# Adding the adapter product in PSUM and normalising on ScalarE, in a two-layer routed kernel

### What does this kernel compute?

```python
x = x + _L0_ffn_ref(_L0_cond_ref(x, itok_B_0_63, L0_cond_W, L0_cond_b), ...)   # three matrices, tanh
x = x + _L1_ffn_ref(_L1_cond_ref(x, itok_B_0_8, ...), router_w, router_b, expert_weights)

def _L1_cond_ref(hidden_states, language_ids, W1, b1, W2, b2, gamma, beta):
    h = jnp.einsum('bsh,bha->bsa', hidden_states, W1[language_ids]) + b1[language_ids][:, None, :]
    h = jax.nn.relu(h)
    adapted = jnp.einsum('bsa,bah->bsh', h, W2[language_ids]) + b2[language_ids][:, None, :]
    x = hidden_states + adapted
    mean = jnp.mean(x, axis=-1, keepdims=True)
    var = jnp.mean(jnp.square(x - mean), axis=-1, keepdims=True)
    normed = (x - mean) * jax.lax.rsqrt(var + LN_EPS)
    return normed * gamma[language_ids][:, None, :] + beta[language_ids][:, None, :]
```

### What does the change do?

The turned x1 rows stay in the bank, and bias and adapter product accumulate onto them, so z = x1 + adapted stands in PSUM; ScalarE still copies x1 to SBUF for the residual between the two. VectorE takes the statistics from the bank. A new VectorE stage `nb` computes -mean * rstd, and a new ScalarE stage `zs` writes z * rstd - mean * rstd to SBUF, tile by tile. `gb` now puts gamma of two tiles into one bank and beta of two tiles into the other, and VectorE multiplies and adds over 512 columns. The list of stages is new throughout; its first lines are shown.

```diff
 ORDER = """
-prepare | combine1 | ohc 0 | h0 0 0 | h0 0 1 | ldx 0 | ad 0 0 | combine2 | ldw 0 | ohc 1 | ad 0 1 | ld_rest
-ad 0 2 | ohl 0 | h0T 0 | ad 0 3 | select | x1T 0 | x1 0 | aT 0 | we 0 | h0 1 0 | z 0 | h0 1 1 | ad 1 0 | gb 0 0
-h0T 1 | ldx 1 | ad 1 1 | ad 1 2 | ohl 1 | gb 0 1 | ld2 0 | ad 1 3 | gb 0 2 | x1T 1 | ltri | gb 0 3 | ohc 2
...
+prepare | ldx 0 | ad 0 0 | ad 0 1 | ohc 0 | combine1 | ohc 1 | h0 0 0 | select | ohc 2 | h0 0 1 | ldw 0
+ld_rest | ldw 1 | ldx 1 | ld2 0 | ad 0 2 | combine2 | h0T 0 | ad 0 3 | x1T 0 | ohl 0 | ld_we | aT 0 | x1 0 | z 0
+we 0 | zs 0 | h0 1 0 | nb 0 | h0 1 1 | ohc 3 | ad 1 0 | gb 0 0 | ad 1 1 | gb 0 1 | gb 0 2 | gb 0 3 | ad 1 2
...
 # TensorE, x1
-                            last = tr(col[half][:, (t % 2) * D + k * P:(t % 2) * D + (k + 1) * P],
-                                      x1T[:, k, tile_of(t)], ident)
+                            last = mm(col[half][:, (t % 2) * D + k * P:(t % 2) * D + (k + 1) * P],
+                                      x1T[:, k, tile_of(t)], ident, start=(t % 2 == 0 and k == 0), stop=False,
+                                      is_transpose=True, skip_group_check=True)
 # TensorE, z
-                        mm(here, flat(oh_lang[g % 2][:, PAIR * t:PAIR * (t + 1), :]), tabs[:, 0:D], start=True,
-                           stop=False)
-                        last = mm(here, aT[:, t, :], w2_sb[g % 2][:, t, :], start=False, stop=True)
+                        mm(here, flat(oh_lang[g % 2][:, PAIR * t:PAIR * (t + 1), :]), tabs[:, 0:D], start=False,
+                           stop=False, skip_group_check=True)
+                        last = mm(here, aT[:, t, :], w2_sb[g % 2][:, t, :], start=False, stop=True,
+                                  skip_group_check=True)
 # TensorE, gb
-            def gb_(g, t):
-                if t < 2:
-                    pe.wait_ge(dve_z, HALVES * g + t + 1)
+            def gb_(g, i):
+                half, beta = i // 2, i % 2
+                if half == 0:
+                    pe.wait_ge(act_zs, TILES * g + 2 * beta + 2)
+                elif beta:
+                    pe.wait_ge(dve_xn, HALVES * g + 1)
                 else:
-                    pe.wait_ge(dve_xn, TILES * g + t - 1)
-                mm(col[t % 2][:, :], flat(oh_lang[g % 2][:, PAIR * t:PAIR * (t + 1), :]), tabs[:, D:3 * D], start=True,
-                   stop=True).then_inc(mm_gb, 1)
+                    pe.wait_ge(dve_xc, HALVES * g + 1)
+                for t in (2 * half, 2 * half + 1):
+                    last = mm(col[beta][:, (t % 2) * D:(t % 2 + 1) * D],
+                              flat(oh_lang[g % 2][:, PAIR * t:PAIR * (t + 1), :]),
+                              tabs[:, (1 + beta) * D:(2 + beta) * D], start=True, stop=True)
+                last.then_inc(mm_gb, 1)
 # ScalarE, new
+            def scaled(g, t):
+                if t == 0:
+                    act.wait_ge(dve_nbias, g + 1)
+                    if g >= 2:
+                        act.wait_ge(mm_xnT, K2 * (g - 1))
+                        if g - 2 in SPARSE:
+                            act.wait_ge(scattered[g % 2], scatter_no(g - 2))
+                fn(xn[g % 2][:, t, :], col[t // 2][:, (t % 2) * D:(t % 2 + 1) * D], ACT.Identity, bias=nbias[:, t:t + 1],
+                   scale=rstd[:, t:t + 1]).then_inc(act_zs, 1)
+            def zs_(g):
+                for t in range(TILES):
+                    scaled(g, t)
 # VectorE, z
-                z = xn[g % 2]
-                if g >= 2:
-                    dve.wait_ge(mm_xnT, K2 * (g - 1))
-                    if g - 2 in SPARSE:
-                        dve.wait_ge(scattered[g % 2], scatter_no(g - 2))
-                for half in range(HALVES):
-                    dve.wait_ge(act_x1, HALVES * g + half + 1)
-                    dve.wait_ge(mm_z, HALVES * g + half + 1)
-                    tiles = slice(2 * half, 2 * half + 2)
-                    tt(flat(z[:, tiles, :]), col[half][:, :], flat(x1[:, g, tiles, :]), ALU.add).then_inc(dve_z, 1)
-                    dve.wait_ge(dve_z, HALVES * g + half + 1)
-                    for t in (2 * half, 2 * half + 1):
-                        nc.vector.bn_stats(stats[:, t, :], z[:, t, :]).then_inc(dve_stats, 1)
+                for t in range(TILES):
+                    dve.wait_ge(mm_z, HALVES * g + t // 2 + 1)
+                    nc.vector.bn_stats(stats[:, t, :], col[t // 2][:, (t % 2) * D:(t % 2 + 1) * D]).then_inc(dve_stats, 1)
...
 # VectorE, nb and gb
-            def gb_(g, t):
-                to = xn[g % 2][:, t, :]
-                dve.wait_ge(mm_gb, TILES * g + t + 1)
-                stt(to, to, mean[:, t:t + 1], col[t % 2][:, 0:D], ALU.subtract, ALU.mult).then_inc(dve_xc, 1)
+            def nb_(g):
+                if g > 0:
+                    dve.wait_ge(act_zs, TILES * g)
                 dve.wait_ge(pool_rstd, g + 1)
-                dve.wait_ge(dve_xc, TILES * g + t + 1)
-                stt(to, to, rstd[:, t:t + 1], col[t % 2][:, D:2 * D], ALU.mult, ALU.add).then_inc(dve_xn, 1)
+                stt(nbias[:, :], mean, -1.0, rstd[:, :], ALU.mult, ALU.mult).then_inc(dve_nbias, 1)
+            def gb_(g, i):
+                half, beta = i // 2, i % 2
+                to = flat(xn[g % 2][:, 2 * half:2 * half + 2, :])
+                dve.wait_ge(mm_gb, TILES * g + i + 1)
+                if beta:
+                    dve.wait_ge(dve_xc, HALVES * g + half + 1)
+                    tt(to, to, col[1][:, :], ALU.add).then_inc(dve_xn, 1)
+                else:
+                    dve.wait_ge(act_zs, TILES * g + 2 * half + 2)
+                    tt(to, to, col[0][:, :], ALU.mult).then_inc(dve_xc, 1)
```

More of the change, by code:

```diff
@@ L64 @@
 ORDER = """
-prepare | combine1 | ohc 0 | h0 0 0 | h0 0 1 | ldx 0 | ad 0 0 | combine2 | ldw 0 | ohc 1 | ad 0 1 | ld_rest
-ad 0 2 | ohl 0 | h0T 0 | ad 0 3 | select | x1T 0 | x1 0 | aT 0 | we 0 | h0 1 0 | z 0 | h0 1 1 | ad 1 0 | gb 0 0
-h0T 1 | ldx 1 | ad 1 1 | ad 1 2 | ohl 1 | gb 0 1 | ld2 0 | ad 1 3 | gb 0 2 | x1T 1 | ltri | gb 0 3 | ohc 2
-we 1 | ldw 1 | xnT 0 | we 2 | aT 1 | lgT 0 | split 0 | x1 1 | lg 0 | h0 2 0 | z 1 | ad 2 0 | gb 1 0 | ad 2 1
-h0 2 1 | gb 1 1 | y 0 0 | ld_we | ad 2 2 | exp 0 | h0T 2 | ad 2 3 | gb 1 2 | y 0 1 | gb 1 3 | ldx 2 | gate 0
@@ new lines @@
+ld_rest | ldw 1 | ldx 1 | ld2 0 | ad 0 2 | combine2 | h0T 0 | ad 0 3 | x1T 0 | ohl 0 | ld_we | aT 0 | x1 0 | z 0
+we 0 | zs 0 | h0 1 0 | nb 0 | h0 1 1 | ohc 3 | ad 1 0 | gb 0 0 | ad 1 1 | gb 0 1 | gb 0 2 | gb 0 3 | ad 1 2
+ohl 1 | h0T 1 | xnT 0 | ad 1 3 | split 0 | x1T 1 | we 1 | we 2 | lgT 0 | h0 2 0 | x1 1 | lg 0 | aT 1 | y 0 0
+z 1 | ldw 2 | ldx 2 | exp 0 | zero 0 | ad 2 0 | h0 2 1 | nb 1 | zs 1 | y 0 1 | gb 1 0 | ohl 2 | ad 2 1 | gb 1 1
+ld2 1 | h0T 2 | gb 1 2 | ad 2 2 | y 0 2 | ldx 3 | gb 1 3 | gate 0 | add 0 0 | we 3 | ad 2 3 | x1T 2 | add 0 1
@@ new lines @@
+xnT 1 | h0 3 0 | lgT 1 | ltri | aT 2 | ld2 2 | x1 2 | ad 3 0 | lg 1 | h0 3 1 | z 2 | zero 1 | h0T 3 | scat 1 0
+rank 1 | nb 2 | y 0 3 | add 0 2 | ohl 3 | ohc 4 | zs 2 | ad 3 1 | y 0 4 | x1T 3 | add 0 3 | gb 2 0 | ad 3 2
+ldw 3 | zero 2 | gb 2 1 | scat 1 1 | ldw 4 | ad 3 3 | y 0 5 | gb 2 2 | gb 2 3 | scat 1 2 | add 0 4 | y 0 6
+add 0 5 | exp 1 | xnT 2 | ldw 5 | aT 3 | x1 3 | ad 4 0 | lgT 2 | ld2 3 | scat 1 3 | add 0 6 | z 3 | scat 2 0
+ad 4 1 | nb 3 | h0 4 0 | lg 2 | y 0 7 | zs 3 | add 0 7 | y 0 8 | gb 3 0 | ldx 4 | scat 2 1 | gb 3 1 | h0 4 1
@@ new lines @@
+ld2 4 | ad 4 2 | out 0 0 | ld2 5 | rank 2 | gb 3 2 | exp 2 | ad 4 3 | gb 3 3 | out 0 1 | y 0 9 | ldx 5 | add 0 8
+h0T 4 | ohl 4 | xnT 3 | y 0 10 | lgT 3 | ldx 6 | scat 2 2 | x1T 4 | add 0 9 | lg 3 | y 0 11 | y 0 12 | ldw 6
+ohc 5 | ad 5 0 | scat 2 3 | bld 0 0 | rank 3 | scat 3 0 | aT 4 | ad 5 1 | scat 3 1 | bld 0 1 | count 0 | x1 4
+ad 5 2 | bld 0 2 | bld 0 3 | h0 5 0 | z 4 | h0 5 1 | scat 3 2 | add 0 10 | nb 4 | add 0 11 | y 0 13 | add 0 12
+gb 4 0 | gb 4 1 | zs 4 | ldw 7 | ohc 6 | h0T 5 | bld 0 4 | scat 3 3 | ad 5 3 | add 0 13 | ohc 7 | y 0 14
@@ new lines @@
+gb 4 2 | ohl 5 | bld 0 5 | gb 4 3 | exp 3 | ohl 6 | x1T 5 | xnT 4 | y 0 15 | add 0 14 | ereg 0 0 | add 0 15
+lgT 4 | x1 5 | bld 0 6 | lg 4 | aT 5 | bT 0 0 | h0 6 0 | ad 6 0 | rank 4 | z 5 | bT 0 1 | by 0 0 | ad 6 1
+ldx 7 | nb 5 | zs 5 | exp 4 | h0 6 1 | scat 4 0 | bst 0 0 | bT 0 2 | by 0 1 | ld2 6 | gb 5 0 | bld 0 7
+scat 4 1 | bld 0 8 | ad 6 2 | gb 5 1 | bld 0 9 | scat 4 2 | bld 0 10 | bT 0 3 | by 0 2 | gb 5 2 | bT 0 4
+bst 0 1 | gb 5 3 | by 0 3 | out 0 2 | bld 0 11 | bst 0 2 | bT 0 5 | bst 0 3 | h0T 6 | by 0 4 | ycal 0 | bT 0 6
@@ new lines @@
+x1T 6 | gates 0 | ad 6 3 | bst 0 4 | bld 0 12 | xnT 5 | bld 0 13 | by 0 5 | by 0 6 | bT 0 7 | lgT 5 | x1 6
+ld2 7 | aT 6 | bld 0 14 | lg 5 | by 0 7 | scat 4 3 | bld 0 15 | bT 0 8 | exp 5 | z 6 | zs 6 | h0 7 0 | nb 6
+by 0 8 | gb 6 0 | scat 5 0 | scat 5 1 | bT 0 9 | bst 0 5 | bld 1 0 | scat 5 2 | bst 0 6 | rank 5 | h0 7 1
+bld 1 1 | gb 6 1 | bld 1 2 | gb 6 2 | bT 0 10 | bst 0 7 | h0T 7 | by 0 9 | bT 0 11 | bld 1 3 | ad 7 0 | gates 1
```

(59 more changed lines are left out.)

### Where does the old version spend its time?

The page is one execution under the profiler, slowest core; times in us unless marked ns, Lnnn a source line. Parts: engine busy times, 40 slices in busy tenths (PEclk is TensorE's granted clock), DMA queues, the critical chain, the costliest instruction groups (busy, mean ns, idle before and its releaser), DMA issues.

```text
span 287.6 us, 6437 instructions
## 1 busy us (share of the span) xinstructions
PE 253.3 (88%) x1918; PEld 199.6 (69%) x1918; DVE 214.6 (75%) x643; ACT 115.1 (40%) x258; POOL 134.6 (47%) x147
## 2 busy tenths in 40 slices
PE   0987979998999989999899999999898989999740
PEld 0555647776677667767688987897787878898420
DVE  1032677889982697879778488898987999989992
ACT  2053377364125235144346672665334624224000
POOL 5001043132385068476006451284377777677760
PEclk9999999999999999999999999999999999999985
DMA  6999999795334614694597677454689999989762
GB/s 206 379 319 332 316 359 346 235 296 157 117 104 151 254 55 149 185 352 161 183 338 252 196 235 229 148 167 148 212 270 303 297 309 283 301 267 298 214 188 100
DMA packets 49305, 67.65 MB, mean 235 GB/s; under 512 B 6756, under 2 KB 36196, under 8 KB 49272
## 3 DMA queue, kind: packets, MB, share of 16 engines
q1 hardware_dynamic: 35256, 45.61, 49.1%
q0 software_dynamic: 4608, 12.59, 13.5%
q10 hardware_dynamic: 9408, 9.05, 9.3%
HBM read 44.55 MB, written 22.68 MB: 234 GB/s over the span
## 4 chain that ended last, share of the span: by engine, by line
PE 51%; DVE 32%; issue 5%; DMA 5%; SPq 2%; ACT 2%; POOL 1%; DVEq 0%; ACTq 0%; POOLq 0%
PE bank L485 6%; DVE x L1237 5%; PE bank L671 5%; PE bank L673 4%; PE bank L672 4%; PE bank L652 3%; PE bank L557 3%; PE bank L698 3%; PE bank L700 3%; PE bank L699 3%; DMA xg<-xn,xidx 2%; DVE xn L1042 2%; DMA w_cat<-L0W 2%; DVE xd_lo L1204 2%; DVE hT_lo L996 2%
## 5 line engine op out<-in xcount | busy, mean ns | idle before, releaser
L919 POOL DMA_INDIRECT xg<-xn,xidx x48 | 47.3, 985 | 39.2 <-DVE xidx L1097 27.7
L937 POOL DMA_INDIRECT w_cat<-yg,yidx x48 | 47.2, 984 | 15.9 <-issue 13.1
L671 PE MATMUL bank<-we_hi,xd_hi 128*128 x138 | 41.4, 300 | 3.1 <-DVE xd_lo L1204 3.0
L673 PE MATMUL bank<-we_hi,xd_lo 128*128 x138 | 38.9, 282 | 0.0
L672 PE MATMUL bank<-we_lo,xd_hi 128*128 x138 | 38.8, 281 | 0.0
L485 PE MATMUL bank<-w_cat,xT_sb 128*64 128x256 f32 x256 | 34.7, 392 | 0.0
L900 POOL TENSOR_TENSOR x1T<-x1T,xT_sb 128x512 f32<-128x512 f32 x15 | 19.0, 1283 | 33.2 <-ACT x1T L781 33.2
L1237 DVE SCALAR_TENSOR_TENSOR x<-bank,gate_all,x 128x256 f32<-128x256 f32 x64 | 30.8, 482 | 3.9 <-PE bank L700 2.0
L909 POOL TENSOR_TENSOR rstd<-moments,minus_half 128x4 f32<-128x4 f32 x8 | 8.3, 1039 | 54.2 <-DVE moments L1032 54.2
L840 ACT ACTIVATE y_sb<-bank 128x512 f32<-128x512 f32 (+1 forms) x36 | 20.9, 579 | 30.7 <-PE bank L673 30.0
L1204 DVE TENSOR_TENSOR xd_lo<-bank,xd_hi 128x512 fp32r<-128x512 f32 (+1 forms) x36 | 23.8, 665 | 10.9 <-ACT xd_hi L827 10.8
(11 more groups left out here) (164 smaller groups left out, 575.2 us busy)
## 6 DMA issues: line engine op xcount, KB each, us to landing
w_cat<-L0W SPq DMA_DIRECT2D x64, 256.0 KB, 4.8
staged<-xg SPq DMA_DIRECT2D x69, 128.0 KB
yg<-y_sb ACTq DMA_DIRECT2D x33, 256.0 KB, 3.5
xT_sb<-xT SPq DMA_DIRECT2D x8, 512.0 KB, 3.9
w_sb<-W SPq DMA_DIRECT2D x64, 64.0 KB
out<-x SPq DMA_DIRECT2D x32, 128.0 KB
xg<-y_sb SPq DMA_DIRECT2D x24, 128.0 KB
x<-We SPq DMA_DIRECT2D x4, 512.0 KB, 8.7
```

What stands on the lines that cost most here:

```text
L671: mm(here, hi, w_hi, start=(c == 0), stop=False)
L673: last = mm(here, lo, w_hi, start=False, stop=(c == K2 - 1))
L919: nc.gpsimd.indirect_dma_start(out=xg[:, :], out_offset=bass.IndirectOffsetOnAxis(ap=xidx[:, g, c, t:t + 1], axis=0), in_=xn[g % 2][:, t, ...
L937: nc.gpsimd.indirect_dma_start(out=ga[k % GRING][:, c, :], out_offset=None, in_=yg[p][:, :], in_offset=bass.IndirectOffsetOnAxis(ap=yidx[: ...
```

### How fast was the old version?

| what | before |
|---|---|
| time, median of 3 runs | 289.98 us (289.21 to 291.75) |
| the profiled execution: its time / its span | 289.43 us / 287.6 us |
| busy: TensorE / its weight loads | 253.3 us (88%) / 199.6 us (69%) |
| busy: VectorE | 214.6 us (75%) |
| busy: GpSimd / ScalarE | 134.6 us (47%) / 115.1 us (40%) |
| chain that ended last | TensorE 51%, VectorE 32%, issue 5%, DMA 5% |
| DMA | 67.65 MB, mean 235 GB/s |

### Did it help?

Slower: a run takes 3.0% more time than it did.

The changed kernel takes 299.87 us (median of 4 runs, 296.78 to 302.56) against 290.38 us before. The ratio is 1.0304, with a 95% interval of 1.0232 to 1.0375: slower by about 9 us. The ratio leaves out the run of 302.56 us, which counts as slow; the other three have a median of 299.16 us. The profiled execution took 300.58 us and has a span of 298.7 us.

The account below looks back on a forecast made before the run. TensorE and VectorE were taken to share the limit from 50 to 260 us. Of about 18 us off VectorE, a quarter to a third, 5 us, was to shorten TensorE's idle time: 290 - 5 = 285 us, range 279 to 292.

Parts of the forecast that it names:

- What the change does to VectorE: z add and gamma and beta passes, 41.5 us, go; 21.8 us and under 2 us come back; about 18 us less.
- ScalarE's part: 32 added ScalarE operations on 128x256, 10 to 19 us more, which ScalarE, 40% busy, can take.
- the 5 us of gain that were counted: TensorE's idle time, in gaps and the tail backlog: a quarter to a third of VectorE's 18 us is won.
- the sum: Whole kernel: 290 us less 5 us of gain gives 285 us.
- the reading that after 260 us only adds and combines are left: Tail after 260 us: normalisation over, TensorE idle 13.75 of 28 us, VectorE the fuller engine.
- The way to the slower side that was named: Column banks held longer for rstd and ScalarE, TensorE standing 1 us a group longer: 294 us; slower by over 1% 0.23.

### Why was the prediction wrong?

285 us was forecast, in a range of 279 to 292 us, with 0.54 for faster; 299.87 us was measured.

The main cause: with the new list of stages GpSimd's run of indirect transfers (8 scatters and 48 gathers of rows) starts later and has six more scatters among its gathers, and the kernel ends with that run. Its last gather begins at 289.62 us instead of 278.47 us, 11.15 us later, while TensorE's last matmul starts at the same time as before (277.75 against 277.66 us). With 12 of the 48 gathers left out and nothing else changed, the changed kernel fell from 299.87 to 290.73 us, and the kernel before only from 289.17 to 288.22 us. And the list alone, on the old data flow (z added on VectorE, gamma and beta applied in its two passes), made the kernel 304.82 us long, against 289.58 us. Two times show why the run starts late: TensorE finishes the gamma and beta rows of group 6 at 192.74 us instead of 187.04 us, with the same stages left, and the indices that the scatters of group 6 need are written at 218.04 us instead of 203.57 us.

- What the change does to VectorE was right. The forecast took 41.5 us away and put under 24 us back, 18 us less. The new passes measure 23.5 us, so 18.0 us less; the statistics, now read from PSUM, kept their time (12.1 against 12.0 us). Its busy time, in which instructions that overlap count once, fell by 14.6 us.
- ScalarE's part was right: 10 to 19 us more were forecast, the new passes take 15.5 us.
- What the data flow is worth came out near the 5 us of gain that were counted, but on the new list alone: there the kernel takes 304.82 us with the old flow and 299.87 us with the new one, a gain of 5 us, or of 7 us by the ratios to the kernel before. On the list of before the new flow costs 36 us (325.89 against 289.58 us). The forecast had the gain in TensorE's idle time. Its last matmul starts 3.6 us earlier with the new flow on the new list (277.75 against 281.39 us), which fits, but no run took that apart, and the agreement in size is in part luck.
- The step that failed is the sum, 290 us less 5 us of gain: the re-placed stages have no term in it. The list was treated as neutral; it cost 15 us on the old flow.
- With it failed the reading that after 260 us only adds and combines are left, with VectorE the fuller engine. The combines wait for gathers (9.3 us in the changed kernel, 0.0 us before), and in the kernel before GpSimd's run already went from 204.5 to 279.4 us, broken by no more than one wait of 1.56 us and one small operation. In the busy row of the last stretch it looked half idle, 14.87 of 28 us: the 0.30 us of issue after each transfer of 0.95 us are not counted as busy, and the stretch ran past the last gather.
- The way to the slower side that was named, TensorE standing about 1 us a group longer for rstd and ScalarE, 294 us, was not what happened. TensorE waits for the normalised rows for 1.9 us in all. With the old list, where nothing fills that gap, it waits 25.6 us and the kernel takes 325.89 us. So the flow, with its stages placed as here, needed another list. That filling this gap is what makes GpSimd's run start later is not shown.

The gap itself can be read in the chain of the changed kernel, start and length in us, from the last adapter product of a group to its first gamma product:

```profile
127.59 0.45 PE bank L560 x2
...
128.06 0.77 DVE stats L1034 x2
...
129.87 1.05 POOL rstd L934
...
131.03 0.17 DVE nbias L1054
...
131.22 1.94 ACT xn L813 x4
...
133.21 0.51 PE bank L574 x2
```

From 128.04 to 133.21 us VectorE, GpSimd, VectorE again and ScalarE hand on to one another, 5.2 us; ScalarE's four passes, 1.94 us, are the longest link.

Still open: with 12 gathers left out of both, the changed kernel is 2.5 us longer (290.73 against 288.22 us). Group 6's gathers begin 2.62 us later in it (271.71 against 269.09 us), in both kernels behind a combine of VectorE's that gives a buffer free; why this combine comes later was not taken apart. Nor is it settled which placements make TensorE 5.7 us late at group 6. A part of it is seen: a wait of TensorE of 2.9 us ahead of 120 us, told of below, and behind it, from 120 to 124 us, a mean granted clock of 0.63; but no run took it away. Moving the routing of group 6 ahead gave 298.37 us, and the old order behind the last beta product of group 6 gave 297.69 us; in both TensorE ended later (its last matmul starts at 281.37 and 285.93 us), so it is not shown that a list with an earlier GpSimd run and the new data flow reaches the time of before.

### What carries over to other kernels?

When a change comes with a new order of stages, the order is a term of the sum: ask of each engine when its last unbroken run of work begins, and what the new order puts ahead of that beginning. An engine can set the end of a kernel with a busy share of 45% of the span, as GpSimd did here: where every instruction has issue time behind it, count instructions times their spacing and not busy time. Ask of a longer chain across engines what stands in its gap: here the same chain was 1.9 us of waits with one list and 25.6 us with another.

### What did the runs show of the hardware?

An operation of VectorE over 128x32 elements with two inputs in SBUF, a compare and a multiply, takes 192 ns in the mean of the kernel before and once took 3.02 us in the changed kernel. VectorE in order of time, then GpSimd:

```profile
113.51 3.02 DVE L1083 SCALAR_TENSOR_TENSOR key<-sh,head_in 128x32 f32<-128x32 f32 x1
```

```profile
113.95 2.52 POOL L925 TENSOR_TENSOR x1T<-x1T,xT_sb 128x512 f32<-128x512 f32 x2
```

It ended at 116.53 us, 0.06 us after two GpSimd additions that read and write SBUF. TensorE waited 2.9 us at the rank product that needs the result; it is busy for 1.23 us of 116 to 120 us, and from 120 to 124 us the granted clock has a mean of 0.63, time at 1.2 GHz beside time at 2.4 GHz. The Trainium skill, in "SBUF — State Buffer", section "SBUF: two separate sides", says that VectorE and GpSimd share one pair of ports as an exclusive lock, also for a VectorE operation with two SBUF inputs against a GpSimd operation that reads SBUF, and that the other side blocks fully. The trace agrees: the 3.02 us end with the additions. It does not show why the additions went first, since VectorE's recorded start lies 0.44 us ahead of theirs. No run here moved one of the two apart.

From the first gather on, GpSimd's indirect transfers stand 1.25 to 1.26 us apart in the median of every kernel here: 0.95 us and 0.30 us of issue. Single ones take up to 1.42 us. The Trainium skill, in "DMA: Bandwidth & Descriptors", section "SWDGE vs HWDGE vs iDMA", says that only one software queue is allocated for them. The page of the profile agrees so far as it shows one software queue, with 4608 packets; no run here tried a second one.
